# Expert and router weights of an attention and expert kernel: centred and split in their own layout and turned by DMA

**Profiler page.** How to read it: one execution, slowest core, us unless ns; L and a number is a source line. 1 busy time by engine, 2 the same in 40 slices (tenths; PEclk the granted TensorE clock), 3 DMA queues, 4 the chain that set the end, 5 groups by cost and what they waited for, 6 DMA issues and landing times.

```text
span 261.3 us, 9104 instructions
## 1 busy us (share of the span) xinstructions
PE 246.4 (94%) x3436; PEld 195.2 (75%) x3436; DVE 208.4 (80%) x415; ACT 196.6 (75%) x413; POOL 196.0 (75%) x231
## 2 busy tenths in 40 slices
PE   7969979999999999999999999999999999999873
PEld 7856957877787878778787878687887878785651
DVE  2393766778798888889797989888888979779984
ACT  1767668797796969696978979696969696786651
POOL 7257399988778888888888787888898887555152
PEclk9997999999999999999999999999999999999999
DMA  7999127945447549363554555553929340202005
GB/s 248 328 287 264 46 43 177 211 103 161 123 168 139 184 118 205 62 206 103 154 171 123 190 137 167 139 184 90 212 66 179 68 120 4 83 3 84 4 18 223
DMA packets 42363, 36.54 MB, mean 140 GB/s; under 512 B 33608, under 2 KB 35656, under 8 KB 42320
## 3 DMA queue, kind: packets, MB, share of 16 engines
q1 hardware_dynamic: 42320, 35.95, 51.7%
HBM read 19.69 MB, written 8.39 MB: 107 GB/s over the span
## 4 chain that ended last, share of the span: by engine, by line
PE 83%; DVE 6%; POOL 3%; issue 3%; ACT 3%; DVEq 0%; POOLq 0%; ACTq 0%
PE M L961 10%; PE T L1094 5%; PE T L935 5%; PE D L1045 4%; PE D L1012 3%; PE S L1110 3%; PE T L995 3%; PE T L1030 3%; PE S L1112 3%; PE S L1111 3%; PE D L1054 3%; PE O L1216 2%; PE T L997 2%; PE T L1031 2%; PE T L996 2%
## 5 line engine op out<-in xcount | busy, mean ns | idle before, releaser
L378 POOL TENSOR_TENSOR p_lo<-prob,p_hi 128x512 f16<-128x512 f32 x60 | 69.6, 1162 | 13.9 <-ACT p_hi L764 13.3
L489 DVE TENSOR_REDUCE nmax<-D 128x8 f32<-128x1024 f32 x32 | 39.1, 1223 | 2.7 <-PE D L1012 0.9
L764 ACT ACTIVATE p_hi<-prob 128x512 f16<-128x512 f32 x64 | 39.7, 627 | 0.0
L385 POOL TENSOR_TENSOR y_sb<-x_sb,o_sb 128x512 f32<-128x512 f32 x30 | 37.9, 1287 | 2.4 <-DVE o_sb L529 2.2
L758 ACT ACTIVATE prob<-D 128x512 f32<-128x512 f32 x64 | 37.7, 598 | 2.3 <-PE D L1054 2.3
L479 DVE TENSOR_TENSOR v_lo<-T,v_hi 128x512 f16<-128x512 f32 x32 | 22.0, 693 | 18.0 <-ACT v_hi L745 16.4
L961 PEld LDWEIGHTS M<-xT,wq 128*128 128x128 f32 x256 | 30.9, 192 | 2.6 <-issue 0.6
L371 POOL TENSOR_TENSOR c_lo<-c_sb,c_hi 128x1024 f16<-128x1024 f32 x15 | 32.1, 2141 | 0.0
L961 PE MATMUL M<-xT,wq 128*128 128x128 f32 x256 | 31.2, 275 | 0.4 <-ACT xT L712 0.4
L1081 PE MATMUL O<-v_hi,p_hi 128*128 128x65 f16 x224 | 27.3, 194 | 1.4 <-issue 0.6
L1082 PE MATMUL O<-v_lo,p_hi 128*128 128x65 f16 x224 | 27.4, 193 | 0.0
(11 more groups left out here) (171 smaller groups left out, 804.7 us busy)
## 6 DMA issues: line engine op xcount, KB each, us to landing
x_sb<-in_x_dram SPq DMA_DIRECT2D x16, 512.0 KB, 3.5
c_sb<-in_ctx_dram SPq DMA_DIRECT2D x16, 512.0 KB, 4.4
out_dram<-o_out SPq DMA_DIRECT2D x15, 512.0 KB, 2.9
wq<-in_L_xattn_Wq_d_dram SPq DMA_DIRECT2D x1, 512.0 KB, 5.9
wqk_f<-in_L_xattn_W_qk_dram SPq DMA_DIRECT2D x1, 512.0 KB, 7.8
wv_f<-in_L_xattn_Wv_u_dram SPq DMA_DIRECT2D x2, 256.0 KB, 8.7
a_f<-in_L_ffn_A_dram SPq DMA_DIRECT2D x1, 512.0 KB
b_f<-in_L_ffn_Bw_dram SPq DMA_DIRECT2D x1, 512.0 KB, 10.6
```

The source lines that it names most:

```text
L378: nc.gpsimd.tensor_tensor(p_lo[:, g, :], prob[:, g, :], p_hi[:, g, :], ALU.subtract).then_inc(plo_ready4, 1)
L385: nc.gpsimd.tensor_tensor(y_sb[:, b % RING, half(k)], x_sb[:, b % RING, half(k)], o_sb[:, b % 2, half(k)], ALU.add).then_inc(y_ready2, 1)
L489: nc.vector.tensor_reduce(nmax[:, :, G4 * j:G4 * j + G4], D[:].rearrange("p z (h t) -> p z h t", t=P), AX.X, ALU.max, negate=True).then_in ...
L764: nc.scalar.activation(p_hi[:, g, :], prob[:, g, :], ACT.Copy).then_inc(phi_ready4, 1)
```

**Old kernel.**

| | before |
|---|---|
| measured time, median of 3 | 261.26 us |
| profiled execution: its own time, span in the profile | 263.13 us, 261.3 us |
| TensorE matmul busy | 246.4 us (94%) |
| VectorE, ScalarE, GpSimd busy | 208.4, 196.6, 196.0 us |
| TensorE busy, 15 to 20 us and 35 to 40 us | 3.12 and 3.68 of 5 us |
| low part of a context on GpSimd, 128x1024 (L371) | 2141 ns |
| low part of a group of probabilities on GpSimd, 128x512 (L378) | 1162 ns |
| normalising pass on GpSimd, 128x1024 (L347), up to 60 us | 1199 ns |
| the three small passes of the scale ahead of it (L307, L308, L310) | 192, 192 and 556 ns |
| bn_stats of 128x512 on VectorE (L443) | 681 ns |

**Reference program.**

```python
def xattn(Q, K, Wq_d, W_qk, Wkv_d, Wv_u):          # 16 heads, LKV = 64
    C_q, C_kv = Q @ Wq_d, K @ Wkv_d
    CqWqk = (C_q @ W_qk).reshape(b, n, 16, 64)
    scores = einsum('bnhl,bkl->bhnk', CqWqk, C_kv) / sqrt(64)
    V_up = (C_kv @ Wv_u).reshape(b, nkv, 16, 64)
    return einsum('bhnk,bkhd->bnhd', softmax(scores), V_up).reshape(b, n, 1024)

def ffn(x, route_w, A, Bw):                        # 8 experts of rank 16, top 1
    logits = einsum('bsd,ed->bse', x, route_w)
    topk_v, topk_idx = top_k(logits, 1)
    route_weight = one_hot(topk_idx[..., 0], 8) * topk_v
    h = einsum('bsd,erd->bser', x, A)
    return einsum('bser,eor->bso', route_weight[..., None] * h, Bw)

# x and ctx_4096: 16 batches of 128 tokens x 1024, float32; all weights float32
x = x + xattn(layernorm(x), ctx_4096, Wq_d, W_qk, Wkv_d, Wv_u)
x = x + ffn(layernorm(x), route_w, A, Bw)
```

**Patch.** The expert weights stay as they lie in memory, one row of 1024 inputs on each partition. VectorE takes their mean by bn_stats, GpSimd subtracts it and scales by 64, ScalarE and GpSimd split them into float16 parts, and two DMA transposes write these into the weight tiles, whose rows are now padded to 144. The transposes of TensorE, the ScalarE copies out of PSUM and the large mean product go. The router's rows keep the old way, with a mean product of 8 columns that now comes one TensorE iteration later. The transposes of the output weights follow as before, but no longer wait for the copies of the expert weights. On GpSimd the low part of the third context moves ahead of the next x's normalising; on ScalarE the high part of the fourth context moves to the end of its iteration. In the lists of these engines the output weights come ahead of the first values.

```diff
@@ -71,10 +72,14 @@
         wv_st = sb("wv_st", [P, E], f16)
         a_f = sb("a_f", [P, E], f32)
         r_f = sb("r_f", [NX, E], f32)
-        ar = sb("ar", [P, C, HR + 1], f32)
-        ar_hi = sb("ar_hi", [P, C, HR + 1], f16)
-        ar_lo = sb("ar_lo", [P, C, HR + 1], f16)
-        ar_raw = sb("ar_raw", [P, C, HR], f32)
+        a_hi = sb("a_hi", [P, E], f16)
+        a_lo = sb("a_lo", [P, E], f16)
+        r_raw = sb("r_raw", [P, C, NX], f32)
+        r_mid = sb("r_mid", [P, C, NX], f32)
+        ar_hi = sb("ar_hi", [P, C, HPAD], f16)
+        ar_lo = sb("ar_lo", [P, C, HPAD], f16)
+        bn_a = sb("bn_a", [P, 2, 6], f32)
+        mv_a = sb("mv_a", [P, 2], f32)
         mean = sb("mean", [P, P], f32)
         b_f = sb("b_f", [P, NX, C, R], f32)
         b_p = sb("b_p", [P, C, NX, R], f32)
...
@@ -268,7 +275,7 @@
             for t in range(2):
                 sp.dma_start(wv_f[t * L:(t + 1) * L, :], w_v).then_inc(wv_in, 16)
             sp.dma_start(a_f[:], a_w.rearrange("e r d -> (e r) d")).then_inc(a_in, 16)
-            sp.dma_start(r_f[:], route_w).then_inc(a_in, 16)
+            sp.dma_start(r_f[:], route_w).then_inc(r_in, 16)
             sp.dma_start(b_f[:], b_w.rearrange("e (p c) r -> p e c r", p=P)).then_inc(b_in, 16)
             load_x(2)
             load_c(2)
...
@@ -281,6 +288,11 @@
                 turn_hi(i)
                 store(i - 5)
                 turn_lo(i)
+                if i == 2:
+                    sp.wait_ge(ahi_ready, 1)
+                    sp.dma_start_transpose(ar_hi[:, :, 0:ER], a_hi[:]).then_inc(aT_in, 16)
+                    sp.wait_ge(alo_ready, 1)
+                    sp.dma_start_transpose(ar_lo[:, :, 0:ER], a_lo[:]).then_inc(aT_in, 16)
                 if i == 1:
                     load_x(3)
                     load_c(3)
...
@@ -334,7 +347,8 @@
                 nc.gpsimd.memset(prefer[:, e:e + 1], float(NX - e)).then_inc(consts, 1)
             nc.gpsimd.memset(v_hi[:, :, :, HD:HD + 1], WS).then_inc(consts, 1)
             nc.gpsimd.memset(v_lo[:, :, :, HD:HD + 1], 0.0).then_inc(consts, 1)
-            nc.gpsimd.memset(ar[:, :, HR:HR + 1], AS / E).then_inc(consts, 1)
+            nc.gpsimd.memset(ar_hi[:, :, HR:HR + 1], AS / E).then_inc(consts, 1)
+            nc.gpsimd.memset(ar_lo[:, :, HR:HR + 1], 0.0).then_inc(consts, 1)
 
             def normal_x(b):
                 if not live(b) or b == 0:
...
@@ -395,9 +409,19 @@
                 nc.gpsimd.tensor_scalar(b_p[:].rearrange("p c e r -> p e c r"), b_f[:], BS, 0.0,
                                         ALU.mult, ALU.add).then_inc(b_scaled, 1)
 
+            def expert_weights_centred():
+                pool.wait_ge(a_stat, 1)
+                nc.gpsimd.tensor_scalar(a_f[:], a_f[:], mv_a[:, 0:1], powers[:, 2:3], ALU.subtract,
+                                        ALU.mult).then_inc(a_centred, 1)
+
             def expert_weights_low():
-                pool.wait_ge(arhi_ready, 1)
-                nc.gpsimd.tensor_tensor(ar_lo[:], ar[:], ar_hi[:], ALU.subtract).then_inc(arlo_ready, 1)
+                pool.wait_ge(ahi_ready, 1)
+                nc.gpsimd.tensor_tensor(a_lo[:], a_f[:], a_hi[:], ALU.subtract).then_inc(alo_ready, 1)
+
+            def router_weights_low():
+                pool.wait_ge(rhi_ready, 1)
+                nc.gpsimd.tensor_tensor(ar_lo[:, :, ER:HR], r_mid[:], ar_hi[:, :, ER:HR],
+                                        ALU.subtract).then_inc(rlo_ready, 1)
 
             def iteration(i):
                 scale_y(i - 5)
...
@@ -406,17 +430,20 @@
                 p_low(i - 3, 0)
                 p_low(i - 3, 1)
                 if i == 3:
-                    expert_weights_low()
+                    expert_weights_centred()
+                    c_low(2)
                 if i != 2:
                     normal_x(i - 1)
+                if i == 3:
+                    expert_weights_low()
                 p_low(i - 3, 2)
                 p_low(i - 3, 3)
+                if i == 3:
+                    router_weights_low()
                 if i == 2:
                     output_weights()
                 if i == 1:
                     normal_x(1)
-                if i == 3:
-                    c_low(2)
                 if i != 2:
                     c_low(i)
 
...
@@ -591,12 +618,18 @@
                 nc.vector.scalar_tensor_tensor(wv_st[L:2 * L, :], wv_f[L:2 * L, :], WS, wv_st[L:2 * L, :],
                                                ALU.mult, ALU.subtract).then_inc(wv_ready, 1)
 
-            def centred_weights():
-                dve.wait_ge(a_mid, 3)
-                dve.wait_ge(m_mm, 1)
-                dve.wait_ge(consts, 1 + 1 + 2 + NX + 3)
-                nc.vector.tensor_tensor(ar[:, :, 0:HR], ar_raw[:], S[:, 0:HR].unsqueeze(1).broadcast_to([P, C, HR]),
-                                        ALU.subtract).then_inc(a_ready, 1)
+            def expert_statistics():
+                dve.wait_ge(a_in, 16)
+                for k in range(2):
+                    nc.vector.bn_stats(bn_a[:, k, :], a_f[:, half(k)]).then_inc(a_bn2, 1)
+                dve.wait_ge(a_bn2, 2)
+                nc.vector.bn_aggr(mv_a[:], bn_a[:]).then_inc(a_stat, 1)
+
+            def router_weights_centred():
+                dve.wait_ge(r_ready, 1)
+                dve.wait_ge(r_mm, 1)
+                nc.vector.tensor_tensor(r_mid[:], r_raw[:], S[:, C * NX:(C + 1) * NX].unsqueeze(1).broadcast_to([P, C, NX]),
+                                        ALU.subtract).then_inc(r_centred, 1)
 
             def context_weights():
                 dve.wait_ge(wkv_in, 16)
...
@@ -630,15 +663,17 @@
                 maximum(i - 2, 1)
                 if i == 2:
                     value_weights()
+                if i == 3:
+                    router_weights_centred()
                 result(i - 5, 0)
                 result(i - 5, 1)
                 attention_output(i - 3)
                 route(i - 4)
+                if i == 2:
+                    expert_statistics()
+                    output_weights()
                 v_low(i - 2, 0)
                 v_low(i - 2, 1)
-                if i == 2:
-                    centred_weights()
-                    output_weights()
                 routed(i - 4)
                 q_low(i - 1)
                 if i == 1:
...
@@ -813,18 +848,18 @@
                 act.wait_ge(wv_in, 32)
                 nc.scalar.activation(wv_st[:], wv_f[:], ACT.Copy, scale=WS).then_inc(wvh_ready, 1)
 
-            def expert_weights():
-                for k in range(2):
-                    act.wait_ge(a_tr, k + 1)
-                    nc.scalar.activation(chunk_half(ar_raw, k)[:, :, 0:ER], in_chunks(O[:, k, :]), ACT.Copy,
-                                         scale=AS).then_inc(a_mid, 1)
+            def router_weights():
                 act.wait_ge(r_tr, 1)
-                nc.scalar.activation(ar_raw[:, :, ER:HR], S[:, 0:C * NX].rearrange("p (c e) -> p c e", e=NX),
-                                     ACT.Copy, scale=AS).then_inc(a_mid, 1)
+                nc.scalar.activation(r_raw[:], S[:, 0:C * NX].rearrange("p (c e) -> p c e", e=NX), ACT.Copy,
+                                     scale=AS).then_inc(r_ready, 1)
+
+            def router_weights_high():
+                act.wait_ge(r_centred, 1)
+                nc.scalar.activation(ar_hi[:, :, ER:HR], r_mid[:], ACT.Copy).then_inc(rhi_ready, 1)
 
             def expert_weights_high():
-                act.wait_ge(a_ready, 1)
-                nc.scalar.activation(ar_hi[:], ar[:], ACT.Copy).then_inc(arhi_ready, 1)
+                act.wait_ge(a_centred, 1)
+                nc.scalar.activation(a_hi[:], a_f[:], ACT.Copy).then_inc(ahi_ready, 1)
 
             def output_weights():
                 act.wait_ge(b_tr, 2)
...
@@ -839,6 +874,8 @@
                 if i == 2:
                     first_x_half()
                     first_context_high(0)
+                if i == 4:
+                    router_weights_high()
                 if i != 3:
                     x_turned(i - 2, 0)
                     x_turned(i - 2, 1)
...
@@ -856,11 +893,10 @@
                     exp_full(0, 1)
                     exp_high(0, 0)
                     exp_high(0, 1)
-                    expert_weights()
+                    output_weights()
                     v_high(0, 0)
                     v_high(0, 1)
-                    output_weights()
-                    expert_weights_high()
+                    router_weights()
                 q_high(i - 2)
                 if i == 3:
                     c_high(2)
...
@@ -870,11 +906,13 @@
                 exp_full(i - 3, 2)
                 w_high(i - 5)
                 exp_full(i - 3, 3)
+                if i == 3:
+                    expert_weights_high()
                 k_twice(i - 2)
                 y_turned_high(i - 4, 1)
                 g_high(i - 2, 0)
                 k_high(i - 2)
-                if i > 2:
+                if i > 3:
                     c_high(i)
```

(49 more changed lines are left out.)

**Predicted.** Start-up hand-offs until about 43 us bound the kernel: TensorE's 2.9 us saving mostly becomes waiting, GpSimd's last low part ends 0.5 us later, its residual comes 1.3 us earlier. Forecast 260.7 us, range 258.7 to 262.6 us.

**Effect.** Slower: a run takes 0.69% more time than it did.

| | before | after |
|---|---|---|
| median of 16 runs each | 262.33 us | 264.28 us |
| lowest and highest | 260.69, 263.2 us | 262.73, 265.9 us |
| profiled execution: time, span | 263.13, 261.3 us | 264.24, 262.4 us |
| TensorE, VectorE, ScalarE, GpSimd busy | 246.4, 208.4, 196.6, 196.0 us | 245.8, 208.8, 195.8, 199.0 us |
| mean granted clock of the span, profiled execution | 0.993 | 0.987 |

The ratio of the times is 1.0069, 95% interval 1.0048 to 1.0090: the kernel became slower by about 1.8 us. The prediction had 260.7 us in a range of 258.7 to 262.6 us; the time lies outside it, on the side that was given a chance of 0.23. Part of the distance is the start of the sum: the kernel before took 262.33 us over its 16 runs, 1.07 us more than the 261.26 us of the three runs that the forecast began with. So a change of -0.6 us was forecast, and about +1.8 us was measured.

What follows compares the result with a forecast made beforehand.

Steps and rivals of the forecast that it cites:

- the side that was given a chance of 0.23: Whole kernel: the outcome that the change makes it slower by over 0.5%, chance 0.23.
- Where the kernel is bound: Start-up until about 43 us: the change counts only by how early TensorE comes through; afterwards TensorE is nearly always busy.
- TensorE's saving: Expert-weight preparation on TensorE: transposes of 1.75 us and means of 2.11 us go, router keeps 1 us; about 2.9 us saved.
- The saving turns into waiting: TensorE in the start-up: the 2.9 us taken from it mostly become waiting.
- The sum on GpSimd: Fourth probability group's low part: 2.14, 2.3, 2.1 and 2.3 us after about 29.1 us end at about 37.9 us, 0.5 us later.
- the strongest other side: TensorE, idler from 27 to 37 us, falls to half speed for some 3 us of matmuls: 262.7 us; no separate chance given.
- Less work on GpSimd behind it: GpSimd behind the probabilities: one context pass instead of two, residual about 1.3 us earlier, paying a little in the next iterations.
- DMA: DMA turns of the expert weights: they have until first use at about 47 us and are off the path.

**Why the prediction was wrong.**

The kernel became slower by 0.69% (ratio 1.0069, 1.0048 to 1.0090), and the main cause is TensorE's granted clock. In the profiled execution of the changed kernel it was at 0.50 from about 34.4 to 41.2 us, over a wait of 1.9 us that began at 35.1 us and then over 4 us of work without a gap; the kernel before had its own, shorter fall at 20 to 24 us. None of the 16 runs of the changed kernel was at full clock throughout: the span's mean clock was 0.978 to 0.993, against 0.992 to 1.000 in 25 runs of the kernel before. With 26 spare transposes on TensorE in two of its waits and nothing else changed, the ratio to the kernel before went from 1.0069 to 0.9986 (0.9957 to 1.0016), about 2.2 us, which is the whole of the loss within the intervals. GpSimd was as late as without them. The smaller part of the shift in the trace, 0.7 of 1.75 us, is GpSimd's later end of the first batch's probabilities, and that part was forecast (at 0.5 us).

The forecast was a change of -0.6 us, from 261.26 to 260.7 us. Of the 3.6 us between 260.7 and the measured 264.28 us, 1.07 us is that the kernel before took 262.33 us over 16 runs and not the 261.26 us of three; the rest is what follows.

Step by step:

- **Where the kernel is bound.** The prediction said that the change counts only by how early TensorE comes through the first 43 us. That held for the changed kernel: the first transposes of y (x plus the attention output, which open the experts' part) came 1.75 us later, the size of the measured loss, and the last ones 1.1 us later. It is not all that counts: with the third context's low part put back behind the probabilities on GpSimd, they came 2.2 us sooner than in the changed kernel (1.0 us of it by an earlier start), and the kernel was no faster (ratio 1.0062), because a context load that came 6 us later held up TensorE for 1.9 us behind them.
- **TensorE's saving.** It was put at 2.9 us of work, by estimate with 1 us left for the router's means. The eight transposes and the wide means did go, but the means of 8 columns took 1.85 us in 16 passes, hardly less than the 2.11 us of the wide ones. The saving is about 2.0 us, and some of that is not work: the eight transposes were timed at 1.75 us while the clock was at 0.50, and eight transposes of the same shape took 1.04 us at 1.00 in the changed kernel. Each of the 16 passes loads 128 columns of weights again, and they follow each other every 1.85 / 16 = 0.116 us; with 128 columns in place of 8 they took 1.95 us. The Trainium skill, "TensorE: Matmul & The Clock Gate", section "LDWEIGHTS (loading the stationary operand)", has a load take the number of its columns divided by 1.2 in ns, by estimate 107 ns for 128; the spacing in the trace agrees roughly, while its single loads are recorded with 196 ns.
- **The saving turns into waiting.** This was right in its direction; that the time was met is luck, as the next point tells. The fourth probability group's low part was forecast at 37.9 us and ended at 38.07 us, against 37.36 us before. With TensorE's preparation mostly left out of the old kernel, and the old order on GpSimd, it ended at 34.7 us and the kernel took 0.9929 of the time before. So leaving the preparation out was worth about 1.9 us there, part of it perhaps clock, as that execution had no fall at 20 to 24 us. In the changed kernel GpSimd ended that group 3.3 us later (2.2 us, counted from its first low parts of probabilities), and so the saving did not pay.
- **The sum on GpSimd.** Its end, forecast at 37.9 us, was met by luck. The centring pass was sized by the normalising pass at 1.2 us and took 3.79 us, until 29.29 us; ScalarE had the third context's high part at 27.9 us instead of the forecast 29.1 us. So the low part behind both began at 29.25 us, as forecast, but held up by the other engine.
- **The step that failed: the clock was kept out of the sum.** The forecast took TensorE's 5 us of matmuls behind GpSimd's last low part at full clock and named the fall only as the strongest other side, with 262.7 us. In the trace these matmuls took 44.59 - 38.07 = 6.5 us instead of 42.84 - 37.36 = 5.5 us: four x transposes 1.09 us where they had been 0.63 us. With the same list on GpSimd and the router's passes widened, they took 5.1 us in an execution at 1.00 throughout. The input of the first y transposes, GpSimd's residual, was there at 42.9 us, 1.7 us before TensorE. The fall also lasted longer than the 3 us assumed: 6.8 us by the stretches (2 us at 0.86 is 0.56 us of low clock, then 6 us, then 0.24 us).
- **What the fall costs from run to run.** Of the changed kernel's 16 runs, eight at a span clock of 0.986 or 0.987 had a mean of 263.7 us, and six at 0.978 to 0.981 one of 265.1 us, 1.4 us more. But the remaining two, at 0.993, took 263.05 and 265.72 us, and with the third context's low part put back the seven runs at 0.993 or 0.994 were slower (mean 264.5 us) than the three at 0.986 or 0.987 (262.9 us). So the mean clock does not give the time by itself. It does not tell where in the span the fall lies, and that is known for the profiled executions alone.
- **Less work on GpSimd behind it.** The residual was forecast 1.3 us earlier and began at 41.62 us instead of 41.49 us, as GpSimd ended the probabilities 0.7 us later and then waited 0.6 us for ScalarE and 0.6 us for VectorE. The shift did shrink from 1.75 us at the first y transposes to 1.1 us at the last, but that it shrank for this reason is not shown.
- **DMA.** The turns of the expert weights were seen off the path, and are: issued at 32.7 and 35.88 us, each 1.2 to 1.3 us, first used at 48.5 us. With all of them in place the kernel with the spare transposes lost nothing.

At full clock the change may be close to even, but only one run speaks for it: a kernel like the changed one in all but the width of the router's passes took 262.36 us in its one run at clock 1.00, beside 261.3 to 262.7 us (mean 262.0 us) in the runs of the kernel before at 1.00 taken with it. The change also moved passes in the lists of ScalarE and VectorE; no run took those moves back, so what they cost or give is not shown.

The Trainium skill says in "TensorE: Matmul & The Clock Gate", section "HAM oscillation — how this bites in real kernels", that waits between bursts of matmuls bring the low rate back, so that the next burst starts slow. The traces agree in the kind of thing: the changed kernel waited 1.9 us for GpSimd and 1.2 us for VectorE between 26 and 40 us, where the kernel before had no wait longer than 0.5 us. They differ in that these waits are neither enough nor needed. The wait of 1.9 us began at 35.1 us, 0.7 us after the clock had fallen, so it can't have set off that fall; it only came ahead of the slow matmuls. With the router's passes widened the same waits of 1.2 and 2.0 us were there in an execution at 1.00 throughout, and with the old kernel's preparation left out TensorE was busy for only 3.31 us of 5 at 1.00. With the spare transposes in place the trace lists no wait of TensorE between 26 and 40 us, and the clock was at 0.50 from 32.6 to 36 us. What exactly sets off the fall stays open. Also open is the gain from a centring pass that doesn't subtract: with it in, on top of the spare transposes, the ratio was 0.9978 (0.9950 to 1.0005) against 0.9986 (0.9957 to 1.0016).

**What to carry to other kernels.**

Work taken from TensorE in a start-up where it waits for others can become a longer wait, as it did here. A fall of the granted clock beside such a wait costs most where it reaches into the dense part behind; here it did, and the kernel ended slower than it was. Read the granted clock of the stretches beside such a wait first, and put a fall into the sum, not beside it. A pass that ran while the clock was low must be priced at both levels. Spare transposes in the wait are a cheap way to test the cost of the clock, but they can delay what another engine needs: with the old order on GpSimd they put off its router pass by 1.3 us, and nothing was gained (ratio 1.0101, 1.0025 to 1.0178, in four runs). Before a pass is moved in one engine's list, look which DMA issues stand behind it in the queue: one moved pass delayed a load by 6 us.

**What the runs showed of the hardware.**

- GpSimd's tensor_scalar over 128x1024 float32 with two operands taken per partition took 3789 ns with subtract and multiply, 1195 ns with add and multiply, at the same place of the same program. Adding the negated mean would give the same values; that kernel was not run.
- A matmul pass of float32 with 8 streamed columns was hardly cheaper than one with 128 or 136: 1.85 us against 1.95 and 2.11 us for 16.
- How much of the span TensorE spent at its low level differed from run to run of one and the same program: the span's mean clock of the changed kernel was 0.978 to 0.993, its time 262.73 to 265.9 us.
- Ten transposes put into the wait ahead of the second batch's keys, which made TensorE busy for 4.87 of 5 us there, did not keep the clock from falling at 32.6 us.
